# Two-layer cross-attention decoder on eight cores: batch-major cross units, joint key projection, single f32 value products

**Profile.** One profiled execution on the slowest core, in us unless ns is written; L12 is line 12 of the kernel. 1 busy time (PEld: TensorE's weight loads), 2 busy tenths in 40 slices (PEclk: granted clock), 3 DMA queues, 4 the chain that ended last, 5 costly groups with the idle time before them and its releaser, 6 DMA issues.

```text
span 215.6 us, 3864 instructions; the slowest of 8 cores (213.9 to 215.6 us)
## 1 busy us (share of the span) xinstructions
PE 199.5 (93%) x1506; PEld 160.3 (74%) x1506; DVE 117.0 (54%) x216; ACT 134.3 (62%) x260; POOL 74.9 (35%) x83
## 2 busy tenths in 40 slices
PE   0498979899999999999999999999999999999995
PEld 0485967678788788888877975898766667677694
DVE  4038676788676566732232458439675774750031
ACT  6236366497788776687966864767556645546522
POOL 7601066984224423322550862549900000000010
PEclk9999999999999999999999999999999999999999
DMA  4999770000000000000000000000000000000000
GB/s 103 291 306 320 175 282 3 2 5 2 0 3 0 0 0 3 0 0 0 0 5 0 0 0 3 0 0 5 0 0 3 0 3 0 5 0 3 0 3 12
DMA packets 3458, 8.28 MB, mean 38 GB/s; under 512 B 784, under 2 KB 1408, under 8 KB 3440
## 3 DMA queue, kind: packets, MB, share of 16 engines
q1 hardware_dynamic: 3152, 7.95, 11.9%
q10 hardware_dynamic: 288, 0.08, 0.2%
HBM read 7.97 MB, written 0.07 MB: 37 GB/s over the span
## 4 chain that ended last, share of the span: by engine, by line
PE 81%; DVE 11%; DMA 3%; ACT 2%; issue 1%; POOL 0%; ACTq 0%; DVEq 0%; POOLq 0%
PE ps L614 8%; PE ps L518 7%; PE ps L672 5%; PE ps L607 5%; PE ps L604 4%; PE ps L652 4%; PE ps L654 4%; PE ps L605 4%; PE ps L653 4%; DVE pmax L545 3%; DMA cols<-in_cols 3%; PE ps L346 3%; DVE pmax L538 3%; PE ps L1101 2%; PE ps L1100 2%; PE ps L290 2%
## 5 line engine op out<-in xcount | busy, mean ns | idle before, releaser
L624 ACT ACTIVATE pT<-ps 125x448 f32<-125x448 f32 x80 | 42.9, 546 | 26.8 <-PE ps L614 25.1
L545 DVE TENSOR_REDUCE pmax<-ps 112x1 f32<-112x500 f32 (+1 forms) x66 | 43.2, 677 | 21.5 <-PE ps L518 21.5
L632 POOL TENSOR_TENSOR p_lo<-pT,p_hi 125x448 fp32r<-125x448 f32 x20 | 23.8, 1188 | 41.2 <-ACT p_hi L628 41.2
L628 ACT CAST p_hi<-pT 125x448 fp32r<-125x448 f32 x48 | 27.3, 569 | 1.4
L317 POOL TENSOR_TENSOR rstd<-var,neg_half 128x1 f32<-128x1 f32 x6 | 3.3, 557 | 70.6 <-DVE var L299 70.6
L518 PE MATMUL ps<-c_hi,q_hi 99*112 99x500 f32 (+1 forms) x66 | 26.2, 402 | 0.9
L632 DVE TENSOR_TENSOR p_lo<-pT,p_hi 125x448 fp32r<-125x448 f32 x28 | 18.2, 650 | 12.3 <-ACT p_hi L628 11.9
L607 PE MATMUL ps<-qk_hi,k_hl 128*125 128x448 f32 x48 | 19.0, 400 | 0.0
L614 PE MATMUL ps<-q_lo,c_hi 99*125 99x448 f32 x48 | 17.9, 373 | 0.4 <-ACT q_lo L593 0.4
L604 PE MATMUL ps<-q_lo,c_hi 96*125 96x448 f32 x48 | 18.2, 380 | 0.0
L652 PE MATMUL ps<-p_hi,cv_hi 125*97 125x448 f32 x48 | 17.7, 369 | 0.1
(11 more groups left out here) (195 smaller groups left out, 408.9 us busy)
## 6 DMA issues: line engine op xcount, KB each, us to landing
ctxa<-in_ctx SPq DMA_DIRECT2D x2, 594.0 KB, 11.1
full<-in_full SPq DMA_DIRECT2D x1, 631.0 KB, 13.8
sa_wq<-in_sa_wq SPq DMA_DIRECT2D x1, 512.0 KB, 6.7
sa_wk<-in_sa_wk SPq DMA_DIRECT2D x1, 512.0 KB, 7.8
sa_wv<-in_sa_wv SPq DMA_DIRECT2D x1, 512.0 KB, 8.7
sa_wo<-in_sa_wo SPq DMA_DIRECT2D x1, 512.0 KB, 10.0
ca_wq<-in_ca_wq SPq DMA_DIRECT2D x1, 512.0 KB, 13.4
ca_wo<-in_ca_wo SPq DMA_DIRECT2D x1, 512.0 KB, 18.3
```

Of the source, the lines that this page charges most:

```text
L545: dve.tensor_reduce(pmax[0:w, u % B, t, i % NB:i % NB + 1], ps[0:w, g % 2, 0:BLK], AX.X, ALU.max).then_inc(sem(n + ".free"), 1)
L624: act.activation(pT[g % (DEPTH, PAIR_DEPTH)[layer]][:, :], ps[0:KP, 2 + g % 3, 0:HS], ACT.Exp, scale=scale).then_inc(sem(n + ".p"), 1)
L628: act.copy(p_hi[g % DEPTH][:, :], pT[g % DEPTH][:, :]).then_inc(sem("ca0.ph"), 1)
L632: eng.tensor_tensor(p_lo[g % DEPTH][:, :], pT[g % DEPTH][:, :], p_hi[g % DEPTH][:, :].bitcast(F32), ALU.subtract).then_inc(sem("ca0" + sig ...
```

**Timings so far.**

| what | value |
|---|---|
| time, median of 3 runs | 218.05 us (217.66 to 218.29) |
| span of the profiled execution, slowest core | 215.6 us |
| spans of the eight cores | 213.9 to 215.6 us |
| TensorE busy | 199.5 us (93%) |
| ScalarE, VectorE, GpSimd busy | 134.3, 117.0, 74.9 us |
| share of the last-ending chain: TensorE, VectorE, DMA, ScalarE | 81%, 11%, 3%, 2% |
| granted TensorE clock | 1.000 (0.999 on one core) |
| VectorE subtraction p_lo, 125x448 (28 of them) | 650 ns each |
| VectorE maximum over 500 keys, and over two times 500 | 677 and 1196 ns each |

**Reference program.**

```python
# per core: x (2, 56, 128), ctx (2, 1500, 96), 16 heads; both layers attend to the same ctx
# layer 0: heads of 64
h = ln1(x); x = attention(h, h, sa_wq, sa_wk, sa_wv, sa_wo, sa_bo) + x
h = ln2(x); x = attention(h, ctx, ca_wq, ca_wk, ca_wv, ca_wo, ca_bo) + x
h = ln3(x); p = h @ ff_w1 + ff_b1; x = (p[:, :512] * gelu(p[:, 512:])) @ ff_w2 + ff_b2 + x
# layer 1: heads of 8
h = ln1(x); q, k, v = split(h @ qkv_w + qkv_b); x = x + causal_attention(q, k, v) @ proj_w + proj_b
h = ln2(x); q = h @ q_w + q_b; k = ctx @ k_w + k_b; v = ctx @ v_w + v_b
x = x + softmax(q @ k.T * 8 ** -0.5, masked) @ v @ out_w + out_b
h = ln3(x); x = x + gelu(h @ mlp1_w + mlp1_b) @ mlp2_w + mlp2_b
```

**Patch.** The units go batch by batch: batch 0's two groups, then batch 1's. A key block holds both head groups at once (6 blocks in place of 12, with the weight of 128 columns not doubled), and one half of the rows of a product goes to each group's unit. The three blocks of batch 0 are made before the cross attention of layer 1, those of batch 1 inside it, at chunks 13, 17 and 21 of 48. The low parts of the first two blocks are made by VectorE, the others by GpSimd, which also makes the high parts of batch 1's. The value products take one f32 context, which GpSimd adds up from the high and low parts inside layer 0's cross attention. The two small loads on ScalarE's queue change places. Heads, picks and fillers are moved to suit, and the penalties' products go ahead of the third normalization.

```diff
-TILES = (((0, 4), (0, 4), (4, BATCH_TILES), (4, BATCH_TILES)), ((0, 4),) * UNITS)
+TILES = (((0, 4), (4, BATCH_TILES)) * B, ((0, 4),) * UNITS)
-HEADS_AT = (NC * B + 4, NC * B + 5)
-PICKS_AT, LAST_PICKS_AT = NC * B + 10, NC * (B + 1) + 8
+HEADS_AT = (NC * 3 + 4, NC * 3 + 5)
+PICKS_AT, LAST_PICKS_AT = NC * 2 + 10, NC * 3 + 8
+KEYS_AT = (NC + 1, NC + 5, NC + 9)
+BY_DVE = 2
+CONTEXT_AT = ((0,), (1, 2, 3), (4, 5), ())
...
         def load_small(act):
+            act.dma_start(cols[:, :], a["cols"]).then_inc(sem("cols_in"), 16)
             act.dma_start(ident[:, :], a["ident"]).then_inc(sem("ident_in"), 16)
-            act.dma_start(cols[:, :], a["cols"]).then_inc(sem("cols_in"), 16)
...
+        def batch_of(u):
+            return u // 2
+        def group_of(u):
+            return u % 2
...
+                if layer == 1 and g in KEYS_AT:
+                    keys_pe(pe, NB + KEYS_AT.index(g))
                 if layer == 1 and g == PICKS_AT:
-                    pick_pe(pe, 0, None)
+                    pe.wait_ge(*upto("keys.f", NB + B - 1))
+                    pick_pe(pe, 0, 0)
                 if layer == 1 and g == LAST_PICKS_AT:
+                    pick_pe(pe, 0, 1)
                     pick_pe(pe, 1, 0)
...
-            pe.matmul(dst, k_wr[0:C, 0, e, :], c_lo[b][:, at], start=True, stop=False)
-            pe.matmul(dst, k_wr[:, 1, e, :], c_hi[b][0:QKB + 1, at], start=False, stop=False)
-            pe.matmul(dst, k_wr[:, 0, e, :], c_hi[b][0:QKB + 1, at], start=False, stop=True
+            pe.matmul(dst, k_wr[0:C, 0, :], c_lo[b][0:C, at], start=True, stop=False)
+            pe.matmul(dst, k_wr[:, 1, :], c_hi[b][0:QKB + 1, at], start=False, stop=False)
+            pe.matmul(dst, k_wr[:, 0, :], c_hi[b][0:QKB + 1, at], start=False, stop=True
                       ).then_inc(sem("keys.T"), 1)
...
-            act.copy(k_hl[:, u, at], ps[:, KEY_BANKS[i], 0:BLK]).then_inc(sem("keys.hi"), 1)
-            act.copy(k_f[i % KEY_BUFS], ps[0:SLOT, KEY_BANKS[i], 0:BLK]).then_inc(sem("keys.f"), 1)
+            if i < NB:
+                for e in range(2):
+                    act.copy(key_rows(i, e)[0], ps[half(e), KEY_BANKS[i], 0:BLK]).then_inc(sem("keys.hi"), 1)
+            if i >= BY_DVE:
+                act.copy(k_f[i - BY_DVE], ps[:, KEY_BANKS[i], 0:BLK]).then_inc(sem("keys.f"), 1)
+        def keys_dve(dve, i, e):
+            high, low_ = key_rows(i, e)
+            dve.wait_ge(*upto("keys.hi", 2 * i + e + 1))
+            dve.tensor_tensor(low_, ps[half(e), KEY_BANKS[i], 0:BLK], high.bitcast(F32), ALU.subtract
+                              ).then_inc(sem("keys.lo"), 1)
...
+        def context_f_pool(pool, i):
+            b, k = i // NB, i % NB
+            at = slice(k * BLK, (k + 1) * BLK)
...
+            pool.tensor_tensor(c_f[b][:, at], c_hi[b][0:ONE + 1, at].bitcast(F32), c_lo[b][:, at].bitcast(F32), ALU.add
+                               ).then_inc(sem("c_f"), 1)
...
-                pe.matmul(dst, c_hi[b][0:ONE + 1, keys].bitcast(F32), v_w[:, :], start=True, stop=False)
-                mm = pe.matmul(dst, c_lo[b][:, keys].bitcast(F32), v_w[0:C, :], start=False, stop=True)
+                mm = pe.matmul(ps[0:KP, VALUE_BANKS[i], j * D:(j + 1) * D], c_f[b][:, keys], v_w[:, :],
+                               start=True, stop=True)
...
@@ block.vector, layer 1 @@
             for par in range(2):
                 v1_blocks_dve(dve, par)
+            for e in range(2):
+                keys_dve(dve, 0, e)
             for j in range(2):
                 sums_dve(dve, "sa1", j)
             heads1_dve(dve)
+            for e in range(2):
+                keys_dve(dve, 1, e)
             dve.wait_ge(*upto("sa1.proj", 1))
```

More of the change, by code:

```diff
@@ L231, in program @@
         vals = sb("vals", [KP, B, NC, GROUPS, 2 * GH_COLS])
+        with ExitStack() as middle:
+            c_f = [middle.enter_context(nc.sbuf_tensor(f"c_f{b}", [ONE + 1, T], F32)) for b in range(B)]
         qk_hi = sb("qk_hi", [128, UNITS, PAIRS, S], F32R)
@@ L301, in ln_dve @@
                 dve.tensor_copy(x[:, :], tokens_).then_inc(sem("x_copied"), 1)
-            for b, k in meanwhile[:1]:
-                context_dve(dve, b, k)
+            for work in meanwhile[:1]:
+                work(dve)
             dve.wait_ge(*upto(n + ".rstd", 1))
@@ L306, in ln_dve @@
                               ).then_inc(sem(n + ".norm"), 1)
-            for b, k in meanwhile[1:]:
-                context_dve(dve, b, k)
+            for work in meanwhile[1:]:
+                work(dve)
             if n == "ln0":
@@ L518, in maximum_pe @@
             pe.matmul(ps[0:w, g % 2, 0:BLK], tile(layer, u, t),
-                      c_hi[u % B][0:(C, CA)[layer], k * BLK:(k + 1) * BLK], start=True, stop=True
+                      c_hi[batch_of(u)][0:(C, CA)[layer], k * BLK:(k + 1) * BLK], start=True, stop=True
                       ).then_inc(sem(n + ".piece"), 1)
@@ L549, in negated_dve @@
             n, w, (first, end) = f"ca{layer}", TILE[layer], TILES[layer][u]
-            m = nmax[0:w, u % B, first:end]
+            m = nmax[0:w, maxima_of(layer, u), first:end]
             dve.wait_ge(*upto(n + ".free", pieces(layer, u) + maxima(layer, u)))
@@ L555, in negated_dve @@
                 dve.wait_ge(*upto("floors", 1))
-            dve.tensor_reduce(m, pmax[0:w, u % B, first:end, 0:NB + layer], AX.X, ALU.max, negate=True
+            dve.tensor_reduce(m, pmax[0:w, maxima_of(layer, u), first:end, 0:NB + layer], AX.X, ALU.max, negate=True
                               ).then_inc(sem(n + ".neg"), 1)
         def shift_parts(layer, u):
-            w, start = TILE[layer], HS * (u // B) if layer == 0 else 0
+            w, start = TILE[layer], HS * group_of(u) if layer == 0 else 0
             for t in range(start // w, (start + HS - 1) // w + 1):
@@ L572, in shift_pe @@
                 bank = g % 2 if u > 0 or i < 2 else 1 - g % 2
-                mm = pe.transpose(ps[0:1, bank, to], nmax[rows_, u % B, t:t + 1], ident[rows_, rows_])
+                mm = pe.transpose(ps[0:1, bank, to], nmax[rows_, maxima_of(layer, u), t:t + 1], ident[rows_, rows_])
                 if u == 0 and i == 1:
@@ L604, in scores_first_pe @@
                 pe.matmul(dst, c_hi[b][0:C, keys], unit(q_lo, u, C), start=True, stop=False)
-                pe.matmul(dst, c_lo[b][:, keys], unit(q_hi, u, C), start=False, stop=False)
+                pe.matmul(dst, c_lo[b][0:C, keys], unit(q_hi, u, C), start=False, stop=False)
             else:
@@ L659, in value_pair_pe @@
             u, c = g // NC, g % NC
-            e, b = u // B, u % B
+            e, b = group_of(u), batch_of(u)
             pe.wait_ge(*upto("ca1.p", g + 1))
-            if c % PB == 1 and u < B:
-                pe.wait_ge(*upto("vals.done", NB * u + c // PB + 1))
+            if c % PB == 1 and e == 0:
+                pe.wait_ge(*upto("vals.done", NB * b + c // PB + 1))
             if c == 1 and u == 0:
@@ L795, in cross_pe @@
                         pe.wait_ge(*upto(n + ".qhi", queries_before(layer, u + 1)))
+                if layer == 1 and group_of(u) == 0 and c % PB == 0:
+                    keys_ready_pe(pe, batch_of(u) * NB + c // PB)
                 if g >= AHEAD:
@@ L828, in cross_pe @@
                     values_pe(pe, g)
-                keys_pe(pe, 0)
+                values_chunk_pe(pe, 0, range(PB))
                 for j in (2, 3):
@@ L852, in first_scores_pe @@
             else:
-                pe.wait_ge(*upto(("ca1.qhi", "vals.done", "ca1.qlo")[c], (2, 5, 2)[c]))
-                pe.wait_ge(*upto("keys.lo", NB))
+                pe.wait_ge(*upto(("ca1.qhi", "keys.lo", "ca1.qlo")[c], (2, 2 * BY_DVE, 2)[c]))
+                keys_ready_pe(pe, 0)
             scores_first_pe(pe, layer, 0, c)
         def queries_before(layer, u):
-            return 2 * (u // B + 1) if layer == 0 else u + 1
+            return 2 * (group_of(u) + 1) if layer == 0 else u + 1
         def cross_act(act, layer):
@@ L871, in cross_act @@
                     split_queries1_act(act, B + QUERIES_AT.index(c - 1) // 2, QUERIES_AT.index(c - 1) % 2)
-                if layer == 0 and u == B and c == TURNED_AT:
+                if layer == 1 and g - 1 in KEYS_AT:
+                    keys_act(act, NB + KEYS_AT.index(g - 1))
+                if layer == 0 and g == TURNED_AT:
                     headsT_out(act.copy, act, 0, 2)
@@ L893, in cross_dve @@
                     heads0_cross_dve(dve, HEADS_AT.index(g - 1))
-                if layer == 1 and g - 1 == PICKS_AT:
+                if layer == 1 and g - 1 == LAST_PICKS_AT:
                     picked_dve(dve, 0)
@@ L907, in cross_pool @@
                     low(pool, g, ".pl_pool")
+                if g % NC == BY_POOL[-1]:
+                    for i in CONTEXT_AT[g // NC]:
+                        context_f_pool(pool, i)
         def queries0_pe(pe):
@@ L1015, in first_maxima1_pe @@
         def first_maxima1_pe(pe):
-            pe.wait_ge(*upto("keys.f", 9))
```

(55 more changed lines are left out.)

211 lines of the change are left out of this document (96 added, 115 removed).

**Outcome.** Slower: a run takes 2.2% more time than it did.

The kernel after takes 222.60 us (median of 4 runs, 222.46 to 222.96) against 217.86 us for the kernel before, run beside it: a ratio of 1.0218, 95% interval 1.0196 to 1.0239. It is 4.7 us slower, outside the range of the prediction.

What follows compares the result with a forecast made beforehand. TensorE was taken to set the pace inside both cross attentions, a chain of short steps between them. Gains of 2.2 us against losses of 3.1 us made it 0.9 us slower: 218.9 us, range 216.7 to 220.6 us.

Steps and rivals of the forecast that it cites:

- Little of the removed work is on the path: Between the cross attentions: 11.5 us of TensorE work leaves, mostly filling waits, so only 2.2 us is gained.
- 0.3 us of that at each of two normalizations: Two normalizations where fillers run past the awaited result: 0.3 us back at each.
- The moved key products cost what TensorE takes for them: Layer 1's cross attention: 9 key products moved in hardly hide, as TensorE is busy 11.93 of 12.20 us; 2.1 us lost.
- The picks per batch: Picks done per batch add 0.3 us.
- 1.2 us back at the first maxima: First maxima, 9.60 us with VectorE busy 7.51: without value products between and their copies ahead of the shift row, 1.2 us gained.
- VectorE's key subtractions put the next normalization off by 0.7 us, less 0.5 us for the fillers taken out: Fourth normalization: two subtractions of about 0.65 us ahead of its statistics delay it about 0.7 us; removed fillers return 0.5 us.
- 0.5 us lost at the start, as the larger ident comes second and a transposition has to follow it: First hT, which waited for cols until 8.05 us: with the small loads swapped it waits for ident, then a transpose; 0.5 us lost.
- Units batch by batch, joint key blocks and context sums on GpSimd free of cost: Layer 0's cross attention: units batch by batch move TensorE work inside it without adding any; no cost entered in the sum.

**Why the prediction was wrong.**

**The main cause.** The change is 4.7 us slower (222.6 against 217.9 us) because it takes some 11.5 us of TensorE work (27 key products of 0.23 us, 24 value products of 0.22 us) out of a stretch where that work filled waits, and lays 2.1 us of it, together with short steps of other engines, where nothing hides. Four costs make it up, and a run that undid or mended the four together and kept the rest of the change took 1.0010 times the kernel before, interval 0.9983 to 1.0036. By the stages of the traces they are 2.05 to 2.1 us for the key products of the second batch inside the cross attention, 1.2 to 1.3 us for TensorE's half clock with GpSimd's queue behind it, 0.9 to 1.0 us for VectorE's key subtractions, and 0.8 to 0.9 us at the start. These sum to 5.0 to 5.3 us; as the spans of one kernel's cores differ by up to 2 us, the last few tenths cannot be assigned. The start was put back only together with the others, so its share rests on the stage alone.

**Little of the removed work is on the path: right in kind, too large in size.** The prediction gave 2.2 us for it, 0.3 us of that at each of two normalizations. Leaving 24 value products (5.3 us) out of the kernel before made it only 0.6 us faster. The step from the statistics of layer 0's last normalization to those of layer 1's first went from 6.23 to 6.03 us, so one of the two 0.3 us came out at 0.2.

**The moved key products cost what TensorE takes for them: right.** Forecast 2.1 us. Two stretches of the cross attention, from one unit's negated maximum to the next, went from 13.04 and 13.03 us to 14.40 and 13.72 us, 2.05 us in all; with the products alone put back ahead of the cross attention they took 13.01 and 13.03 us. This is the largest single cost. The picks per batch, put at 0.3 us, lie in a stretch that grew by 0.16 us (17.84 to 18.00 us).

**1.2 us back at the first maxima: wrong, and the step that failed.** The prediction read VectorE's 7.51 us busy in a window of 9.60 us as room to be won. But the stretch from the first to the negated maximum was 7.38 us, six reductions of about 1.2 us make 7.2 us of it, and the rest of the window was the steps before and behind. With the 24 low-part value products left out of the kernel before it stayed at 7.38 us. And the stretch became slower instead: TensorE was busy for 0.81 us of the 2.70 us of the normalization ahead of it, where it had been busy for all of 2.76 us before, waited again behind the query, and the granted clock stood at 0.50 in place of 1.00, 1.2 and not 2.4 GHz, from 144.3 to 154.6 us of core 7's span. From hT, the normalized and transposed input of the query product, to the first maximum it then took 4.98 us in place of 4.01, and the maxima 7.76 in place of 7.38. So the term that was put at 1.2 us gained came out at about 1.3 us lost, which is 2.5 of the 3.8 us between the loss that was forecast (0.9 us) and the measured one (4.7 us). With idle products in that wait, behind the query product and between the maxima the clock stood at 1.00 there and 0.99 us of these two stages came back, so the emptied stretch and the clock are what made them longer. The Trainium skill gives the clock these two levels, 1.2 and 2.4 GHz, in "TensorE: Matmul & The Clock Gate", Part 1: The HAM clock gate; the records here show 0.50 and 1.00 too. The prediction named no clock at all, though the kernel before has idle products in several waits and its page shows full clock throughout; the fillers' second use, to hold the clock, was not counted.

**What stood behind the clock.** Idle products alone held the clock and won nothing: the kernel took 223.15 us, as ScalarE's copy of the shift row waited behind copies of GpSimd's masks, and those masks behind two key subtractions of 1.25 us. The distance from negated maximum to first exponential grew from 2.00 to 2.75 us, and on two cores the clock fell in that wait and stayed down over the start of the cross attention. With the masks ahead of the subtractions too, the distance was 1.76 us and the kernel took 221.37 us, 1.2 us less than after the change. The clock could not be seen as a cost by itself; with the queue behind it, it is 1.2 us. The masks were never moved without the idle products, so how the 1.2 us divide is open.

**VectorE's key subtractions put the next normalization off by 0.7 us, less 0.5 us for the fillers taken out: too small.** Between the statistics of that normalization and of the one ahead of it the kernel went from 14.41 to 15.29 us, and with the four subtractions later to 14.26 us. Of these 1.03 us the pair ahead of the statistics, which was counted, is 0.85 us; the pair ahead of the softmax sums, which was not, is only 0.18 us, as without it VectorE waits there for TensorE. The larger miss is the 0.5 us that the fillers should have given back: the normalization took 2.37 us from statistics to hT before and 2.27 us after.

**0.5 us lost at the start, as the larger ident comes second and a transposition has to follow it: the transposition right, the size short.** The first hT came at 8.13 us in place of 7.19 on the median core, and at 7.21 us with ident first again. On the median core of every profiled kernel it came at 7.19 to 7.46 us with ident first and at 7.88 to 8.30 us with cols first, 0.8 us later on average. Of that 0.6 us are the transposition and what follows it, the same on every core: hT starts 0.59 us behind the start of the transposition, while before the transposition was long done when cols landed. That ident is larger hardly mattered: on the slowest core the second small load took 6.9 us as cols and 6.6 us as ident. The Trainium skill, "DMA: Bandwidth & Descriptors", section "Issuing engines are not separate DMA queues", states that loads started from different engines run on the same 16 DMA engines and interleave. The trace agrees: the 14.5 KB of cols took 6.9 us behind a 512 KB load issued from SyncE's queue, and 2.6 us when issued ahead of it.

**Units batch by batch, joint key blocks and context sums on GpSimd free of cost: nearly right.** With all three kept and the four costs mended the kernel is as fast as before. But layer 0's cross attention grew from 75.03 to 75.26 us on every core, 0.2 us in all; which of the three does it was not tried. The range, 216.7 to 220.6 us, left out a stretch that gets slower by being emptied.

**What to carry to other kernels.**

Work that fills waits is worth little when it is taken out (here 0.6 us for 5.3 us of TensorE): value a removal by the time from one awaited result to the next, without the fillers, and not by the busy time of the engine. When fillers leave, ask what they held up, TensorE's clock first, and put idle products in their place before the time is judged; then read which queue ends the wait next, as a cost that lies behind another shows only when the first is gone. Work that is moved must go where the receiving engine waits: 2.1 us of products cost 2.05 us in a full stretch and nothing that the stages show in a normalization's wait some 30 us earlier.

**What the runs showed of the hardware.**

The granted clock fell without TensorE having stood still: on core 7 it was busy for 0.81 of 2.70 us, then for 0.71 us of the next one, and was at half clock 1.2 us after the start of the query product. With 2.1 us more of key products in and about that wait it fell too, but about 3 us later, 4.4 us behind hT on the median core in place of 1.3, when the first maxima begin; a kernel whose maxima had idle products between them as well kept 1.000.

Each core can lose the clock by itself. With idle products and GpSimd's old order six cores had a mean clock of 1.000 and two had 0.985 and 0.992, and these two needed 11.8 and 10.7 us for a stretch of 9.8. The time is that of the slowest core, but such a fall is not the only way to become it: two cores shared the longest span, 220.9 us, one that lost the clock and one that kept it at 1.000 and had its first hT as late as 8.7 us.

A ScalarE copy of 64 rows of 500 took as long as one of 128 rows (0.57 us each, two in 1.17 us, against 0.57 us), so that halves of a key block on two row ranges cost two copies. VectorE's subtraction of 64 rows of 500 took 0.68 us, and one of 96 rows of 500 took 0.67 us.

VectorE's subtraction p_lo, which makes the low part of the exponentials, takes longer beside GpSimd's context sum: 1.02 us in the row below, where most take 0.62 us. On core 7 five of the 28 lie beside such sums and take 0.77 to 1.48 us, and the mean went from 650 to 734 ns with the change.

```profile
56.98 1.26 POOL L1139 TENSOR_TENSOR c_f<-c_hi,c_lo 97x500 f32<-97x500 f32 x1
57.70 1.02 DVE L644 TENSOR_TENSOR p_lo<-pT,p_hi 125x448 fp32r<-125x448 f32 x1
```
